# Splitting the matrix products of a second attention into products of 32 columns

## The chip, the cores and the metric

The kernel runs on one core of a Trainium2 chip. The metric is device time in microseconds (us) for one call. TensorE is PE in the profile (its weight loads are PEld), VectorE is DVE, ScalarE is ACT, GpSimd is POOL and the queue of the sync engine is SP.

## What is computed

Two transformer layers on a batch of 4 with 256 tokens of width 256. Layer 0 is a windowed cross attention and a mixture of experts. Layer 1 is a cross attention of 16 heads of width 16 over all 1601 keys, followed by a small feed-forward part. The change touches layer 1 alone:

```python
q = _qdq(x) @ _qdq(wq).T + bq                  # x: 4 x 256 x 256, normalised
kv = cond @ wkv.T + bkv                        # cond: 4 x 1601 x 256
k, v = jnp.split(kv, 2, axis=-1)               # 16 heads of 16
attn = jax.nn.softmax(jnp.einsum('bnhd,bmhd->bhnm', q, k) * scale, axis=-1)
o = jnp.einsum('bhnm,bmhd->bnhd', attn, v).reshape(B, N, C)
out = _qdq(o) @ _qdq(wp).T + bp
...
shared_out = relu(x @ W_up.T) @ W_down.T
y = shared_out + sum(rw) * (x @ W_expert)      # rw: softmax of the two best logits of x @ W_gate.T
```

`_qdq` rounds to 8 bits with one scale a row.

## The kernel before

The second attention is cut into 16 **quads**: for each of the 4 batches, four groups of 4 heads. A quad runs over 13 key tiles (12 of 128 keys and one of 65), so there are 16 x 13 = 208 **steps**. The order of the work is written out by hand: a table, `BESIDE`, says what runs beside each step, and all engines walk through the same table. PE does this in a step:

- `scores` (L1384): for each of the 4 heads one product of bf16, 99 rows of contraction, the 128 keys of the tile as the stationary operand (so 128 columns of TensorE), 256 queries moving. Then ACT takes the exponential (L1796), 128 x 1024 at once, and the semaphore `ex_rdy` tells PE.
- `weigh` (L1404): the value products of the step before. For each head the stationary operand is 17 columns (16 of the head and one of ones), the 256 columns of weights move in f32. The four heads write PSUM partitions 0, 32, 64 and 96 and on, so each stands on its own 32 columns of TensorE.
- `max_scores` (L1304): the scores of the next quad once more, from the side of the queries, in chunks of 400 or 401 keys, only to get each query's maximum. There are 32 chunks a quad, 2 or 3 beside most steps. DVE reduces each chunk (L2126). The chunks go through two PSUM banks, and PE waits for DVE (`mx_rdy`) before it writes a bank again.
- beside some steps, by the table: `keys` (L1108, f32, 400 keys moving, 2 products a chunk) and `values` (L1118, f32, 256 moving, 4 products for two key tiles) for the next batch, `turn_out` (L1413, f32 transposes of a quad's output), `shift` (L1363, eight transposes with 3 columns), the query projection `turn_xq` (L1261), `project_q` (L1270), `turn_q` (L1280), and for the batch before `tail`: `turn_o` (L1433), `project` (L1441), `turn_x` (L1450), `up` (L1462), `gate` (L1469), `down` (L1479) and `expert` (L1488).

An f32 product shows in the profile as two records of PEld and two of PE.

At the end of a quad DVE turns its 32 maxima into a shift (L2129 to L2137, a chain of five small operations), PE transposes it (`shift`), ACT copies it (L1774), and only then may the next quad's scores begin. POOL meanwhile splits the finished keys into three bf16 parts (L871, six stages of 12 operations).

In three quads, `QUARTERED = (1, 14, 15)`, the score and maxima products are already cut into four of 32 columns each, at partitions 0, 32, 64 and 96. In the other thirteen they are products of 128 columns.

PE runs `scores` of two heads, chunks of maxima, `scores` of the other two, chunks, `weigh`, and then what stands beside. `pace` spreads the chunks over the step's columns, also between the products of a `keys` or `values`.

Of the kernel before, what the change touches and what calls it, by code (L numbers as in the profile page):

```python
# [21 lines left out]
BF16 = mybir.dt.bfloat16  # L22
# [50 lines left out]
QUARTERED = (1, 14, 15)  # L73
# [138 lines left out]
def program(nc, x_in, ctx_in, ctx0_in, seg_in, ident_in, tabs_in, kk_in, ones_in, wkvc_in, wkr_in, wkrs_in,  # L212
# [3 lines left out]
    with ExitStack() as ctx:  # L216
# [709 lines left out]
        def _(pe):  # L926
# [176 lines left out]
            def keys(s, c, bnk, between=None):  # L1103
# [8 lines left out]
            def values(b, j, bnk, between=None):  # L1112
# [142 lines left out]
            def turn_xq(b):  # L1255
                bank7(xqT_ev, b + 1)
                pe.wait_ge(xq_rdy, b + 1)
                for i in range(2):
                    for c in range(FC):
                        at = (i * FC + c) * P  # L1260
                        last = nc.tensor.transpose(bank(7).bitcast(BF16)[:, at:at + P], xq[i][:, c * P:(c + 1) * P],  # L1261
                                                   identb[:, :])
                last.then_inc(xqT_mm, 1)

            def project_q(b):
                bank7(q1_rdy, b + 1)
                pe.wait_ge(xqT_ev, b + 1)
                for i in range(2):
                    for k in range(FC):
                        last = mm(bank(7)[:, i * D:(i + 1) * D], xqT2[:, i, k, :], wintT[:, 0, k, :], start=k == 0,  # L1270
                                  stop=k == FC - 1)
                last.then_inc(q1_mm, 1)
# [94 lines left out]
            def scores(quad, kt, first):  # L1367
# [49 lines left out]
            def tail(b, part, between):  # L1417
# [3 lines left out]
                take = bank7 if b + 1 < B else (lambda reader, value: None)  # L1421
                if b + 1 == B and part in ("turn_o", "turn_x"):
# [4 lines left out]
                if part == "turn_o":  # L1427
                    bank7(oiT_ev, b + 1)
                    pe.wait_ge(oi_rdy, b + 1)
                    for i in tiles:  # L1430
                        for c in range(FC):
                            at = (i * FC + c) * P
                            last = nc.tensor.transpose(bank(7).bitcast(BF16)[:, at:at + P],  # L1433
                                                       xq[i][:, c * P:(c + 1) * P], identb[:, :])
                    last.then_inc(oiT_mm, 1)
                elif part == "project":
                    bank7(wp_ev, b + 1)
                    pe.wait_ge(oiT_ev, b + 1)
                    for i in tiles:
                        for k in range(FC):  # L1440
                            last = mm(bank(7)[:, i * D:(i + 1) * D], xqT2[:, i, k, :], wintT[:, 1, k, :],  # L1441
                                      start=k == 0, stop=k == FC - 1)
# [10 lines left out]
                elif part == "up":  # L1453
# [4 lines left out]
                    for f in range(FC):  # L1458
                        for k in range(FC):
                            if f + k >= 1:  # L1460
                                between(4 * D)
                            last = mm(bank(at)[:, f * 2 * P:(f + 1) * 2 * P], wup[:, k, f * P:(f + 1) * P],  # L1462
                                      hT2[:, :, k, :], start=k == 0, stop=k == FC - 1)
                    last.then_inc(up_mm, 1)
                elif part == "gate":
                    take(lg1_rdy, b + 1)
                    for i in tiles:
                        for k in range(FC):
                            last = mm(bank(at)[:, i * E:(i + 1) * E], hT[i][:, k, :], wg[:, k, :], start=k == 0,  # L1469
                                      stop=k == FC - 1)  # L1470
                    last.then_inc(rt_mm, 1)
                elif part == "down":
                    take(d_rdy, b + 1)
                    pe.wait_ge(up_rdy, b + 1)
                    for i in tiles:
                        for k in range(FC):
                            if i + k >= 1:
                                between(4 * D)
                            last = mm(bank(at)[:, i * D:(i + 1) * D], upT[:, k, i * P:(i + 1) * P], wdn[:, k, :],  # L1479
                                      start=k == 0, stop=k == FC - 1)  # L1480
                    last.then_inc(d_mm, 1)
                elif part == "expert":
                    take(y_rdy, 2 * b + 2)
                    for i in tiles:
                        for k in range(FC):
                            if i + k >= 1:
                                between(4 * D)
                            last = mm(bank(at)[:, i * D:(i + 1) * D], hT[i][:, k, :], wex[:, k, :], start=k == 0,  # L1488
                                      stop=k == FC - 1)
                    last.then_inc(y_mm, 1)  # L1490

            def beside(jobs, between):
                for what, *a in jobs:
                    if what == "shift":
                        shift(*a)
                    elif what == "k":
# [4 lines left out]
                        keys(s, c, 7, between)  # L1501
                    elif what == "v":
# [4 lines left out]
                        values(b, j, 7, between)  # L1507
# [10 lines left out]
            for quad in range(QUADS + 2):  # L1518
                for kt in range(KT):
# [7 lines left out]
                    width = QUARTER if quad in QUARTERED else P  # L1527
# [18 lines left out]
                    while maxima:  # L1546
                        max_scores(*maxima.pop(0)[1:], width)
# [794 lines left out]
```

## Time and profile before

| | |
|---|---|
| median of 3 runs | 771.19 us (769.51 to 773.81) |
| span of the profiled execution | 776.8 us |
| second attention, first to last exponential | from 322.5 to 753.0 us |
| its last tail | 753.0 to 776.8 us |
| busy PE, DVE, ACT, POOL in the whole span | 709.2, 545.7, 385.8, 216.4 us |

The profiled execution is one run of its own, 5.6 us (0.7%) longer than the median. Busy time of PE counts from the first start to the modelled end of matmuls that overlap, so a PE that is always busy is not one that always streams. Where it matters the starts of neighbouring groups are to be compared. Quads are told apart in time by the start of their first exponential.

### The profile page before, as it was taken

Reading aid. Unit: us, or ns where it says so; the run is one execution under the profiler, and the core shown is the slowest. Engines: PE = TensorE matmul, PEld = TensorE weight load, DVE = VectorE, ACT = ScalarE, POOL = GpSimd, SP = SyncE. Lnnn points to the kernel's source line nnn. Section 1 sums busy time; section 2 is a strip of 40 time slices with the busy share of each in tenths; the row PEclk is TensorE's granted clock in tenths of the full one; section 3 lists DMA queues with packets and bytes.
Section 4 is the critical chain, followed back from the end, with each engine's and each line's share of the span. In section 5 each row is a group of like instructions: output and inputs, shape, how many; then the busy total and the mean of one; then the engine's idle time right before and its main releaser. Section 6 shows DMA issues by size and latency. Waiting matters only on the chain.

```text
span 776.8 us, 14424 instructions
## 1 busy us (share of the span) xinstructions
PE 709.2 (91%) x5641; PEld 421.0 (54%) x5643; DVE 545.7 (70%) x1200; ACT 385.8 (50%) x532; POOL 216.4 (28%) x212
## 2 busy tenths in 40 slices
PE   7999999988979896998898899999999999899986
PEld 4445767764858774345444445544545654345544
DVE  4977989553643516888878877877887777987814
ACT  2101443545534451356666574566665466664770
POOL 2398313131563125303405214003305002200000
PEclk9999999999999999899999999999999999999999
DMA  9900000204366858920882872902593900560000
GB/s 297 358 0 1 1 2 1 85 0 182 105 242 216 164 151 157 120 51 22 141 93 85 159 95 85 120 2 71 123 125 86 131 10 1 120 73 14 3 2 14
DMA packets 40366, 72.05 MB, mean 93 GB/s; under 512 B 6308, under 2 KB 27684, under 8 KB 39397
## 3 DMA queue, kind: packets, MB, share of 16 engines
q1 hardware_dynamic: 37416, 60.39, 37.0%
q0 software_dynamic: 2736, 9.07, 4.6%
q10 hardware_dynamic: 144, 1.64, 0.6%
q8 instruction: 47, 0.77, 0.5%
q14 instruction: 23, 0.19, 0.1%
HBM read 48.66 MB, written 22.42 MB: 92 GB/s over the span
## 4 chain that ended last, share of the span: by engine, by line
PE 55%; DVE 21%; issue 14%; POOL 4%; DMA 3%; ACT 3%; SPq 0%; POOLq 0%; DVEq 0%; ACTq 0%
PE ps L1304 11%; PE ps L1404 9%; PE ps L1384 7%; DVE small L2126 5%; PE ps L1118 5%; PE ps L1108 5%; PE ps L1218 2%; POOL r L790 2%; PE ps L1032 2%; PE ps L1075 2%; PE ps L1063 2%; DVE small L1936 1%; DVE r L1904 1%; DVE r L1911 1%; DVE r L1834 1%
## 5 line engine op out<-in xcount | busy, mean ns | idle before, releaser
L2126 DVE TENSOR_REDUCE small<-ps 128x1 f32<-128x400 f32 (+1 forms) x512 | 284.7, 572 | 86.8 <-PE ps L1304 77.7
L1796 ACT ACTIVATE r<-ps 128x1024 f32<-128x1024 f32 (+1 forms) x208 | 212.0, 1024 | 89.6 <-PE ps L1384 87.6
L1304 PE MATMUL ps<-r 96*128 96x400 bf16 (+3 forms) x689 | 172.9, 340 | 20.2 <-DVE small L2126 14.2
L1404 PE MATMUL ps<-r 128*17 128x256 f32 (+1 forms) x1664 | 130.0, 384 | 2.8 <-ACT r L1796 2.4
L1384 PE MATMUL ps<-r 99*128 99x256 bf16 (+3 forms) x1288 | 125.7, 272 | 0.4 <-ACT r L1774 0.4
L1304 PEld LDWEIGHTS ps<-r 96*128 96x128 bf16 (+1 forms) x689 | 49.9, 96 | 131.3 <-DVE small L2126 90.8
L1384 PEld LDWEIGHTS ps<-r 99*128 99x128 bf16 (+3 forms) x1288 | 83.6, 98 | 28.7 <-issue 4.2
L871 POOL TENSOR_TENSOR r<-r 128x401 bf16<-128x401 f32 (+3 forms) x72 | 66.4, 955 | 91.7 <-ACT r L1633 90.8
L1118 PE MATMUL ps<-wkvT,r 128*128 128x256 f32 (+1 forms) x208 | 55.1, 382 | 2.8 <-issue 2.3
L1404 PEld LDWEIGHTS ps<-r 128*17 128x17 f32 (+1 forms) x1664 | 29.8, 95 | 47.0 <-issue 35.2
L1108 PE MATMUL ps<-r,wkvT 128*128 128x400 f32 (+1 forms) x128 | 52.2, 504 | 1.4 <-DVE x L1942 1.0
L799 POOL TENSOR_TENSOR r<-r,small 128x1024 f32<-128x1024 f32 x16 | 30.1, 1901 | 67.3 <-DVE small L1937 67.3
L910 POOL TENSOR_TENSOR small<-small 128x2 f32<-128x2 f32 x4 | 2.8, 700 | 157.9 <-DVE small L2215 157.9
L790 POOL TENSOR_TENSOR r<-r 64x512 f32<-64x512 f32 x32 | 40.5, 1265 | 13.5 <-DVE r L1911 11.0
L1118 PEld LDWEIGHTS ps<-wkvT,r 128*128 128x128 f32 (+1 forms) x208 | 37.2, 187 | 11.0 <-issue 3.0
L1610 ACT ACTIVATE r<-r 128x1024 f32<-128x1024 f32 x16 | 16.1, 1048 | 48.9 <-DVE r L1927 48.9
L1644 ACT ACTIVATE r<-ps 128x512 f32<-128x512 f32 (+1 forms) x28 | 15.9, 567 | 48.8 <-PE ps L1118 36.1
L1218 PE MATMUL ps<-r 128*128 x120 | 31.2, 405 | 7.2 <-issue 5.6
L1632 ACT ACTIVATE r<-ps,bk 128x400 f32<-128x400 f32 (+1 forms) x32 | 19.1, 596 | 37.0 <-PE ps L1108 37.0
L1590 ACT ACTIVATE r<-ps 128x512 f32<-128x512 f32 x32 | 17.5, 595 | 39.2 <-PE ps L1048 39.2
L2045 DVE TENSOR_TENSOR r<-ps,r 128x256 f32<-128x256 f32 x20 | 8.5, 424 | 37.8 <-ACT r L1678 30.1
L1032 PEld LDWEIGHTS ps<-r 128*128 128x128 f32 x256 | 33.6, 192 | 1.8
(260 smaller groups left out, 985.8 us busy)
## 6 DMA issues: line engine op xcount, KB each, us to landing
r<-kscr SPq DMA_DIRECT2D x90, 200.1 KB, 8.8
kscr<-r SPq DMA_DIRECT2D x18, 400.2 KB, 3.6
r<-in_ctx_dram SPq DMA_DIRECT2D x3, 1601.0 KB
r<-xscr SPq DMA_DIRECT2D x14, 256.0 KB
yscr<-r SPq DMA_DIRECT2D x14, 256.0 KB, 3.4
xscr<-hT SPq DMA_DIRECT2D x1, 2432.0 KB, 22.2
kscr<-r POOLq DMA_DIRECT2D x6, 400.2 KB, 4.3
r<-qscr SPq DMA_DIRECT2D x18, 128.0 KB, 5.4
```

The lines of the kernel that those rows point to most:

```text
L790: nc.gpsimd.tensor_tensor(q, q, ropet[n % 2][at, :], ALU.add).then_inc(q_rdy, 1)
L799: nc.gpsimd.tensor_tensor(sm[t % 2][:, heads, :], sm[t % 2][:, heads, :], rec0[t % 2][:, heads].unsqueeze(2).to_broadcast([P, H // 2, K0]) ...
L871: last = nc.gpsimd.tensor_tensor(into[:, a:a + n], kf[s][:, a:a + n], of[:, a:a + n], ALU.subtract)
L1032: last = mm(bank(g)[:, k * K0:(k + 1) * K0], qf(h)[:, at], kf0[h % 2][:, b * K0:(b + 1) * K0], start=False, stop=True, skip_group_check=True)
L1108: last = mm(bank(bnk)[:, 0:n], wkvT[:, k, (s % 2) * P:(s % 2 + 1) * P], ctxT[:, k, a:a + n], start=k == 0, stop=k == FC - 1)
L1118: last = mm(bank(bnk)[0:n, (i % 2) * D:(i % 2 + 1) * D], ctxT[:, k, i * P:i * P + n], wkvT[:, k, D:2 * D], start=k == 0, stop=k == FC - 1)
L1218: last = mm(bank(2 + n % 2)[:, t * D:(t + 1) * D], xsT[:, t, k, :], gu[:, k, bass.ds(owners[n][t], D)], start=k == 0, stop=k == FC - 1)
L1304: last = mm(bank(ca % 2)[r:r + width, 0:m], qst[0:SROWS, h, q0 + r:q0 + r + width], kst[0:SROWS, s % 2, h % HALF, a:a + m], start=True, st ...
L1384: last = mm(bank(2 + 2 * (i % 2), 2)[r:z, k * LQ:(k + 1) * LQ], kst[0:SROWS + 3, s % 2, h % HALF, kt * P + r:kt * P + z], qst[0:SROWS + 3, ...
L1404: last = mm(bank(6)[32 * k:32 * k + VW, 0:LQ], vx[0:n, b % 2, kt, h, :], pr[i % 3][0:n, k * LQ:(k + 1) * LQ], start=kt == 0, stop=kt == KT ...
L1796: fn(pr[i % 3][0:n, :], bank(2 + 2 * (i % 2), 2)[0:n, :], ACT.Exp, scale=SCALE1)\
L2126: v.tensor_reduce(mxc[quad % 2][:, n:n + 1], bank(ca % 2)[:, 0:m], AX_X, ALU.max).then_inc(mx_rdy, 1)
```

## The change

Every product of 128 columns that runs beside the value products is cut into four of 32, at PSUM partitions 0, 32, 64 and 96. A tile of 65 keys is cut into 32, 32 and 1. This holds for scores and maxima in all quads, for `keys` and `values` of batches 2 and 3, for the bf16 transposes `turn_xq` and `turn_o`, for both projections, and for `up`, `gate`, `down` and `expert` of batches 0 to 2. The f32 transposes (`turn_out`, `turn_q`, `turn_x`) and everything of the last batch's tail keep 128 columns, as does what runs before step 0 of quad 0. Operands, data types, chunk order and all waits stay, and the instruction order of DVE, ACT, POOL and SP is the same.

```diff
-QUARTERED = (1, 14, 15)
...
+            def product(into, weights, moving, width, k=0, steps=1):
+                n = weights.shape[1]
+                for r in range(0, n, width):
+                    z = min(r + width, n)
+                    last = mm(into[r:z], weights[:, r:z], moving, start=k == 0, stop=k == steps - 1,
+                              skip_group_check=width < P)
+                return last
+
+            def turn(into, src, width):
+                for r in range(0, src.shape[1], width):
+                    last = nc.tensor.transpose(into[r:r + width], src[:, r:r + width], identb[:, :])
+                return last
...
-                    last = mm(bank(bnk)[:, 0:n], wkvT[:, k, (s % 2) * P:(s % 2 + 1) * P], ctxT[:, k, a:a + n],
-                              start=k == 0, stop=k == FC - 1)
+                    last = product(bank(bnk)[:, 0:n], wkvT[:, k, (s % 2) * P:(s % 2 + 1) * P], ctxT[:, k, a:a + n],
+                                   width, k, FC)
...
-                        last = mm(bank(bnk)[0:n, (i % 2) * D:(i % 2 + 1) * D], ctxT[:, k, i * P:i * P + n],
-                                  wkvT[:, k, D:2 * D], start=k == 0, stop=k == FC - 1)
+                        last = product(bank(bnk)[0:n, (i % 2) * D:(i % 2 + 1) * D], ctxT[:, k, i * P:i * P + n],
+                                       wkvT[:, k, D:2 * D], width, k, FC)
...
-                    width = QUARTER if quad in QUARTERED else P
-                    for r in range(0, n, width):
-                        z = min(r + width, n)
+                    for r in range(0, n, QUARTER):
+                        z = min(r + QUARTER, n)
...
+                width = QUARTER if b + 1 < B else P
...
-                            last = mm(bank(at)[:, f * 2 * P:(f + 1) * 2 * P], wup[:, k, f * P:(f + 1) * P],
-                                      hT2[:, :, k, :], start=k == 0, stop=k == FC - 1)
+                            last = product(bank(at)[:, f * 2 * P:(f + 1) * 2 * P], wup[:, k, f * P:(f + 1) * P],
+                                           hT2[:, :, k, :], width, k, FC)
...
-                        keys(s, c, 7, between)
+                        keys(s, c, 7, between, QUARTER)
...
-                        values(b, j, 7, between)
+                        values(b, j, 7, between, QUARTER)
...
-                            max_scores(*maxima.pop(0)[1:], width)
+                            max_scores(*maxima.pop(0)[1:], QUARTER)
```

PE in quad 10, steps 8 and 9, the second with a chunk of keys beside it. Before (the size is columns by moving columns; L1384 scores, L1404 value products, L1304 maxima, L1108 keys):

```order
L1384 MATMUL ps<-r 128x256 x4
L1404 MATMUL ps<-r 17x256 x4
L1304 MATMUL ps<-r 128x401
L1108 MATMUL ps<-r,wkvT 128x401
L1304 MATMUL ps<-r 128x400
L1108 MATMUL ps<-r,wkvT 128x401
L1304 MATMUL ps<-r 128x400
L1384 MATMUL ps<-r 128x256 x4
```

The same place after the change (L1397 scores, L1417 value products, L1318 maxima, L1107 keys):

```order
L1397 MATMUL ps<-r 32x256 x16
L1417 MATMUL ps<-r 17x256 x4
L1318 MATMUL ps<-r 32x401 x4
L1107 MATMUL ps<-r,wkvT 32x401 x4
L1318 MATMUL ps<-r 32x400 x4
L1107 MATMUL ps<-r,wkvT 32x401 x4
L1318 MATMUL ps<-r 32x400 x4
L1397 MATMUL ps<-r 32x256 x16
```

Nothing has moved. Each product of 128 columns stands there as four of 32, and the value products are no longer between products of another width.

PE in quad 10, step 2, where the output of the quad before is transposed. Before (L1413 is that transpose):

```order
L1404 MATMUL ps<-r 17x256 x4
L1304 MATMUL ps<-r 128x400
L1413 MATMUL ps<-ident,r 128x128 x2
L1304 MATMUL ps<-r 128x401
L1384 MATMUL ps<-r 128x256 x4
```

After (L1426 is the transpose):

```order
L1417 MATMUL ps<-r 17x256 x4
L1318 MATMUL ps<-r 32x400 x4
L1426 MATMUL ps<-ident,r 128x128 x2
L1318 MATMUL ps<-r 32x401 x4
L1397 MATMUL ps<-r 32x256 x16
```

Here the one pair of products that stays at 128 columns now stands between products of 32, where before it stood among its like.

## Rows read from the trace of the kernel before

**Rows 1.** The page's engines, and two of its costliest groups (busy, mean | idle before).

```profile
PE 709.2 (91%) x5641; PEld 421.0 (54%) x5643; DVE 545.7 (70%) x1200; ACT 385.8 (50%) x532; POOL 216.4 (28%) x212
...
L2126 DVE TENSOR_REDUCE small<-ps 128x1 f32<-128x400 f32 (+1 forms) x512 | 284.7, 572 | 86.8 <-PE ps L1304 77.7
L1796 ACT ACTIVATE r<-ps 128x1024 f32<-128x1024 f32 (+1 forms) x208 | 212.0, 1024 | 89.6 <-PE ps L1384 87.6
```

**Rows 2.** Timeline of PE in quad 11, scores at 128 columns: start, length.

```profile
654.35 0.63 PE L1404 MATMUL ps<-r 128*17 128x256 f32 x8
654.91 0.34 PE L1304 MATMUL ps<-r 96*128 96x401 bf16 x1
655.09 0.60 PE L1384 MATMUL ps<-r 99*128 99x256 bf16 x4
655.53 0.33 PE L1304 MATMUL ps<-r 96*128 96x400 bf16 x1
655.79 0.63 PE L1404 MATMUL ps<-r 128*17 128x256 f32 x8
```

**Rows 3.** Timeline of PE in quad 1, already cut to 32 columns.

```profile
363.97 0.61 PE L1404 MATMUL ps<-r 128*17 128x256 f32 x8
364.40 0.34 PE L1304 MATMUL ps<-r 96*32 96x400 bf16 x4
364.57 0.61 PE L1384 MATMUL ps<-r 99*32 99x256 bf16 x16
365.01 0.35 PE L1304 MATMUL ps<-r 96*32 96x400 bf16 x4
365.18 0.61 PE L1404 MATMUL ps<-r 128*17 128x256 f32 x8
```

**Rows 4.** Busy by stretch (PE PEld DVE ACT POOL, clock, DMA): quads 1, 14, 10, 12.

```profile
350.80:377.40 26.60, 22.18 (x444) 12.88 (x436) 22.65 (x45) 17.17 (x21) 14.28 (x15) 1.00 0.34 46
...
719.80:739.40 19.60, 18.31 (x422) 10.05 (x418) 16.05 (x36) 14.55 (x17) 0.00 (x0) 1.00 0.01 3
...
611.80:640.70 28.90, 28.77 (x233) 15.46 (x232) 20.92 (x44) 17.78 (x22) 0.00 (x0) 1.00 0.37 51
...
667.10:690.30 23.20, 22.04 (x204) 9.99 (x204) 21.15 (x52) 15.29 (x17) 0.00 (x0) 1.00 0.96 151
```

**Rows 5.** The same view, the thirteen quads of 128 columns together.

```profile
sum 370.70, PE 352.44 PEld 180.91 DVE 298.61 ACT 226.36 POOL 66.73; mean PE 27.11 PEld 13.92 DVE 22.97 ACT 17.41 POOL 5.13
```

**Rows 6.** Timeline of DVE: in quad 13 with idle time, in quad 1 without.

```profile
705.60 1.18 DVE L2126 TENSOR_REDUCE small<-ps 128x1 f32<-128x400 f32 x2 [0.26 <-PE ps L1304]
...
361.94 6.50 DVE L2126 TENSOR_REDUCE small<-ps 128x1 f32<-128x401 f32 x11
```

**Rows 7.** Timeline of PE in quad 10, a step with keys beside it.

```profile
631.08 0.62 PE L1404 MATMUL ps<-r 128*17 128x256 f32 x8
631.63 0.34 PE L1304 MATMUL ps<-r 96*128 96x401 bf16 x1
631.82 0.84 PE L1108 MATMUL ps<-r,wkvT 128*128 128x401 f32 x2
...
634.21 0.63 PE L1404 MATMUL ps<-r 128*17 128x256 f32 x8
```

**Rows 8.** Weight loads by shape (busy, mean ns).

```profile
L1384 PEld LDWEIGHTS ps<-r 99*128 99x128 bf16 x624 | 61.0, 98 | 22.1 <-issue 4.1 <-ACT r L1774 0.2
L1404 PEld LDWEIGHTS ps<-r 128*17 128x17 f32 x1536 | 27.6, 95 | 42.2 <-issue 34.1 <-ACT r L1796 6.2
L1108 PEld LDWEIGHTS ps<-r,wkvT 128*128 128x128 f32 x128 | 22.6, 192 | 11.7 <-issue 6.3 <-ACT r L1633 2.8
L1384 PEld LDWEIGHTS ps<-r 99*32 99x32 bf16 x600 | 16.6, 97 | 5.8 <-ACT r L1774 0.9 <-issue 0.2
L1063 PEld LDWEIGHTS ps<-r 128*64 128x64 f32 x64 | 3.3, 139 | 6.0 <-issue 5.0
```

**Rows 9.** Timeline of DVE, end of quad 3: one operation of the shift chain.

```profile
427.06 0.88 DVE L2136 CAST nst<-small 128x8 bf16<-128x8 f32 x1
```

More of the change, by code:

```diff
@@ L1100, in _, with keys @@
             far_ids(pe, found, general_tensor)
-            def keys(s, c, bnk, between=None):
+            def product(into, weights, moving, width, k=0, steps=1):
[9 more added lines that the diff above has]
+                return last
+            def keys(s, c, bnk, between=None, width=P):
                 a, n = CH[c]
@@ L1107, in keys, with values @@
                         between(4 * n)
-                    last = mm(bank(bnk)[:, 0:n], wkvT[:, k, (s % 2) * P:(s % 2 + 1) * P], ctxT[:, k, a:a + n],
-                              start=k == 0, stop=k == FC - 1)
+                    last = product(bank(bnk)[:, 0:n], wkvT[:, k, (s % 2) * P:(s % 2 + 1) * P], ctxT[:, k, a:a + n],
+                                   width, k, FC)
                 last.then_inc(k_mm, 1)
-            def values(b, j, bnk, between=None):
+            def values(b, j, bnk, between=None, width=P):
                 for i in range(2 * j, min(2 * j + 2, KT)):
@@ L1260, in turn_xq @@
                         at = (i * FC + c) * P
-                        last = nc.tensor.transpose(bank(7).bitcast(BF16)[:, at:at + P], xq[i][:, c * P:(c + 1) * P],
-                                                   identb[:, :])
+                        last = turn(bank(7).bitcast(BF16)[:, at:at + P], xq[i][:, c * P:(c + 1) * P],
+                                    P if b == 0 else QUARTER)
                 last.then_inc(xqT_mm, 1)
@@ L1269, in project_q @@
                     for k in range(FC):
-                        last = mm(bank(7)[:, i * D:(i + 1) * D], xqT2[:, i, k, :], wintT[:, 0, k, :], start=k == 0,
-                                  stop=k == FC - 1)
+                        last = product(bank(7)[:, i * D:(i + 1) * D], xqT2[:, i, k, :], wintT[:, 0, k, :],
+                                       P if b == 0 else QUARTER, k, FC)
                 last.then_inc(q1_mm, 1)
@@ L1440, in tail @@
                         for k in range(FC):
-                            last = mm(bank(7)[:, i * D:(i + 1) * D], xqT2[:, i, k, :], wintT[:, 1, k, :],
-                                      start=k == 0, stop=k == FC - 1)
+                            last = product(bank(7)[:, i * D:(i + 1) * D], xqT2[:, i, k, :], wintT[:, 1, k, :], width,
+                                           k, FC)
                     last.then_inc(wp_mm, 1)
@@ L1468, in tail @@
                         for k in range(FC):
-                            last = mm(bank(at)[:, i * E:(i + 1) * E], hT[i][:, k, :], wg[:, k, :], start=k == 0,
-                                      stop=k == FC - 1)
+                            last = product(bank(at)[:, i * E:(i + 1) * E], hT[i][:, k, :], wg[:, k, :], width, k, FC)
                     last.then_inc(rt_mm, 1)
@@ L1478, in tail @@
                                 between(4 * D)
-                            last = mm(bank(at)[:, i * D:(i + 1) * D], upT[:, k, i * P:(i + 1) * P], wdn[:, k, :],
-                                      start=k == 0, stop=k == FC - 1)
+                            last = product(bank(at)[:, i * D:(i + 1) * D], upT[:, k, i * P:(i + 1) * P], wdn[:, k, :],
+                                           width, k, FC)
                     last.then_inc(d_mm, 1)
@@ L1487, in tail @@
                                 between(4 * D)
-                            last = mm(bank(at)[:, i * D:(i + 1) * D], hT[i][:, k, :], wex[:, k, :], start=k == 0,
-                                      stop=k == FC - 1)
+                            last = product(bank(at)[:, i * D:(i + 1) * D], hT[i][:, k, :], wex[:, k, :], width, k, FC)
                     last.then_inc(y_mm, 1)
@@ L1546, in _ @@
                     while maxima:
-                        max_scores(*maxima.pop(0)[1:], width)
+                        max_scores(*maxima.pop(0)[1:], QUARTER)
         @block.scalar
```

4 lines of the change are left out of this document (1 added, 3 removed).

## The prediction

> **What bounds the kernel now.** I read the page's busy shares first: PE 91%, DVE 70%, ACT 50% of 776.8 us [rows 1]. A share of 91% is not yet a bound, so I next ask who waits for whom in the second attention. ACT's exponentials sat idle 89.6 us before they began, nearly all of it until a score product of PE, and DVE's maxima 86.8 us, 77.7 of them until a chunk of PE [rows 1]. Two engines wait for PE. PE itself shows almost no gap in its timeline, so the question is whether it streams. That is seen from the starts of neighbouring groups, not from lengths. In a plain step of quad 11 the value products start at 654.35 and again at 655.79, so the step takes 1.44 us [rows 2]. In quad 1, which already has the narrow form of scores and maxima, the same list of work goes from 363.97 to 365.18: 1.21 us [rows 3]. The moving columns are the same in both, so 0.23 us of each wide step is not work.
>
> Where it sits is in the same rows. Value products to the next group take 654.91 - 654.35 = 0.56 us wide and 0.43 narrow. A chunk of maxima to the value products takes 655.79 - 655.53 = 0.26 wide and 365.18 - 365.01 = 0.17 narrow. Chunk to scores and scores to chunk take 0.18 and 0.44 wide, 0.17 and 0.44 narrow [rows 2, 3]. So the price lies at the two passages between products of 128 and of 17 columns: 0.13 us out of the value products and 0.09 us into them, 0.22 in all, and 0.00 to 0.01 elsewhere. The Trainium skill has this as a rule (TensorEngine Tiling (Array Packing), Key Properties): changing the tiling mode drains TensorE, a mere change of tile does not. The rows above agree, 0.22 us for two changes.
>
> **The change part by part.** *What is taken away:* two passages in each step of 13 quads that were wide, 13 x 13 = 169 steps. At 0.22 us that is 37 us, the ceiling. The rest is asking in how many of these steps PE sets the end.
>
> *Plain steps.* From one exponential to the next (L1796) about 40 of the 169 take 1.44 us. In those PE is the bound: DVE idles 0.26 us until PE's chunk, for two reductions of 1.18 us [rows 6]. They become 1.22 us. 40 x 0.22 = 8.8 us.
>
> *Steps with f32 products beside them.* In the wide quads there are 23 with keys, 14 with values, and 12 with `up`, `gate`, `down` or `expert`, 49 in all. The keys step of quad 10 runs from 631.08 to 634.21, 3.13 us, and by the table three chunks for DVE stand beside it, 3 x 0.556 = 1.67 us of reductions [rows 1, 7]. PE is the bound there with room to spare. In some dozen others DVE has a rounding or a norm of the same table row to do and is as late as PE. So 37 x 0.2 = 7.4 us.
>
> *Steps with `turn_out`,* 13 of them: the f32 transposes stay wide and now stand between narrow products [second pair of order rows]. Two passages go, two come. 0. The same for `turn_q` and `turn_x`, 5 steps in these quads, which I have counted among no gains.
>
> *The other steps,* about 65: three chunks (a reduction takes 284.7 / 512 = 0.556 us of DVE [rows 1], three take 1.67, as long as the wide step), or a step in which DVE does the biases, scales and norms, or the end of a quad, where PE waits for the shift chain anyway. There a quicker PE waits for `mx_rdy` instead. Between 0 and 0.1 us each; I take 0.03, by the three-chunk steps, which last about 1.65 us in wide and narrow quads alike: 2 us. `shift` (3 columns) loses its two passages too, 13 x 0.2, but it stands in that wait, so it lies in these 2 us.
>
> *What the change adds:* four times the instructions for the same columns. In bf16 the price can be read. 16 narrow score products take 0.44 us from 364.57 to 365.01, four wide ones 0.44 us (655.09 to 655.53) [rows 2, 3]. For f32 with 32 columns and 400 columns moving there is no row. Bounds: from above, the four quarters of a pass load their weights one after the other and hide nothing; from below, the value products, which are f32, 17 columns, four at a time, and take 0.43 us for two passes of 256 in a narrow quad [rows 3], so 0.21 us a pass; a pass of 401 is in proportion 0.34 us, and the keys step, with four of them, 1.36 us longer than a plain one, fits that with its third chunk (3.13 against 1.44 + 1.36 + 0.17 = 2.97 [rows 7]). I take the lower end, 0, because the value products differ from the new ones in 15 columns and in nothing else that a row shows. A load of f32 takes 95 ns at 17 columns, 139 at 64 and 192 at 128 [rows 8], so a quarter's own load gets shorter, and a pass of 256 columns lasts over 0.2 us. Perhaps 0.2 us come back in each of the three `gate` steps, whose 8 loads of 192 ns outlast 8 moving columns: 0.5 us.
>
> There is a rule that speaks against the change. For the bf16 weights the trace shows 98 ns for a load of 128 columns and 97 ns for one of 32 [rows 8], so a quarter costs as long a load as the whole. The Trainium skill gives the reason (TensorE: Matmul & The Clock Gate, Weight-path perf modes): the fast weight load is only taken for 128 columns, and the tiling page has column tiling and fast load exclude each other. What decides is whether four loads overlap. Their busy time is 16.6 us for 600 loads, 0.111 us for each four, against 61.0 / 624 = 0.098 for a whole one [rows 8]. They overlap, and a head's 0.107 us of moving covers it nearly. If they did not, a head would cost 4 x 97 = 388 ns instead of some 108, which rows 3 exclude.
>
> *Sum.* 8.8 + 7.4 + 0 + 2 + 0.5 = 18.7 us. From that goes what DVE loses as its slack goes. In the wide quads DVE is busy 298.6 of 370.7 us, 81% [rows 5]; taking 18.7 away makes it 85%, which is just what narrow quad 1 shows, 22.65 / 26.60 [rows 4]. Narrow quad 14 has 16.05 / 19.60, 82%. A step with DVE late is followed by a plain one that used to absorb it in its 0.26 us of idle, and no longer does. I take a tenth off: 17 us. A check from the other side: a quad can gain 13 x 0.22 less the 0.22 of its `turn_out`, 2.6 us. Quad 12, with DVE at 91% (21.15 / 23.20), has nothing to give. Quad 10, at 72% (20.92 / 28.90), should show nearly all of it [rows 4]. If all but quad 12 did, the gain would be 12 x 2.6 = 31 us, the upper bound I use.
>
> Before, the profiled execution spans 776.8 us and the median is 771.2. I take the 17 us off either: 759.8 us for the span, **754.2 us** for the median.
>
> **The rivals.**
> *VectorE absorbs it.* With PE quicker, DVE is the bound in all steps but those with f32 products. For it: 81% on average is high, three-chunk steps gain nothing, and while POOL splits keys DVE's small operations take five times as long (0.88 us for an 8-element cast [rows 9]), so the quads with POOL busy end in a DVE chain. Against it: quad 1, with all of that, still has runs of 1.21 us steps. It leaves 7.4 us: 763.8 us.
> *Narrow f32 products do not overlap.* Keys, values and the tail make 272 f32 passes in these quads (96 of 400 columns, 176 of 256). If the four quarters of a pass go one after the other by their loads, at 95 to 139 ns each [rows 8], a pass takes 0.38 to 0.56 us instead of 0.34 or 0.21, that is 34 to 82 us more over all, less the 17 gained elsewhere: 788 to 836 us, slower. It turns into a loss from 0.06 us a pass. For it: no row has this shape. Against it: the value products overlap four at a time in f32.
> *The instructions do not come fast enough.* PE runs 444 products in quad 1 instead of some 230, and after the change it does in all quads, also where DMA is busy 0.9 of the time, as in quad 12 (0.96; in quad 14 it is 0.01, in quad 1 0.34 [rows 4]). If PE ran dry once for 1 us with each of the 20 or so blocks of instructions in the busy quads, the gain would be gone: 774 us or more. No row shows such a gap in quad 1.
> *The change does nothing where it should,* since passages between bf16 and f32, not between widths, cost the time. Rows 3 speak against it: narrow bf16 and f32 alternate there for nothing. It would give 771 us.
>
> **How the numbers follow.** Forecast (gain of 9 to 31 us) 0.80; VectorE absorbs it 0.10; f32 products do not overlap 0.05; instructions 0.03; nothing happens 0.02. A measurement of this kernel can tell some 0.5%, 3.9 us, from no change. Faster by more: 0.80 and nearly all of the 0.10, reduced for the case that less than 3.9 us are left: 0.87. Within it: 0.06. Slower: 0.07. The range leaves out the slower cases and the outer tenth of the forecast: from 747 us (24 us gained) to 764 us (the VectorE case).
>
> **What would show it right or wrong.** Plain steps at 1.22 us in quads 10 and 11, with value products to the next chunk 0.43 us; the keys step of quad 10 at 2.9 us; quads 4, 8 and 10 shorter by some 2.5 us, quad 12 by less than 1; DVE's idle time before L2126 smaller by 10 us or more, PE's waits for DVE larger. Wrong, if a pass of narrow f32 keys takes over 0.36 us, if PE shows gaps that no engine released, or if the granted clock, 1.00 in all of rows 4, which is the level of 2.4 GHz, falls in the narrow stretches.

## The result and the profile after

The kernel became slower. The median is 807.62 us (805.48 to 811.59, 4 runs) against 770.35 us (768.08 to 773.81) for the kernel before in the same comparison, a ratio of 1.047 (1.041 to 1.053). The forecast was 754.2 us, with 747 to 764 as its range. The profiled execution spans 807.6 us, against 776.8 us before.

The page of the kernel after, first its engines, then its DMA queue of instructions, and the groups that answer to [rows 1] (busy, mean | idle before):

```profile
PE 696.2 (86%) x9906; PEld 449.0 (56%) x9906; DVE 546.8 (68%) x1200; ACT 385.0 (48%) x532; POOL 217.5 (27%) x212
...
q8 instruction: 80, 1.31, 0.7%
...
L2136 DVE TENSOR_REDUCE small<-ps 128x1 f32<-128x400 f32 (+1 forms) x512 | 284.5, 572 | 120.7 <-PE ps L1318 113.6
L1806 ACT ACTIVATE r<-ps 128x1024 f32<-128x1024 f32 (+1 forms) x208 | 211.3, 1024 | 112.5 <-PE ps L1397 111.5
```

The same line of the page before:

```profile
q8 instruction: 47, 0.77, 0.5%
```

The products and weight loads of PE number 19812 after and 11284 before, 248 and 240 for each packet of this queue. It grows with PE's instructions, and another instruction queue keeps its 23 packets, so it is taken here for the queue that brings PE its instructions, in blocks of 16 KB (1.31 MB / 80).

PE is busy 13 us less (696.2 against 709.2) than before, as the narrower form promised, yet ACT and DVE wait 23 and 34 us longer for it. The page shows PE's busy share falling from 91 to 86%: PE has become an engine that stands still. What it waits for is in the waits of the second attention, 314 to 784 us (engine and line, waited for, total, times, longest). "Issue" is time without a releaser:

```profile
PEld ps L1397 <- issue: 27.4, 26, 7.2
...
PEld ps L1318 <- issue: 21.9, 62, 8.2
PE ps L1397 <- issue: 21.6, 6, 7.0
...
PE ps L1107 <- issue: 11.3, 3, 4.9
PE ps L1318 <- issue: 7.8, 1, 7.8
```

Before, no wait of PE's products on "issue" is among the sixty largest in this stretch, and the longest single one of its weight loads is 2.9 us. Now single ones are 7 to 8 us long. Four of the ten gaps over 2 us, in the timeline of PE after:

```profile
329.45 1.04 PE L1397 MATMUL ps<-r 99*32 99x256 bf16 x15 [6.80 <-issue]
...
455.02 0.82 PE L1397 MATMUL ps<-r 99*32 99x256 bf16 x9 [6.95 <-issue]
...
651.17 0.60 PE L1397 MATMUL ps<-r 99*32 99x256 bf16 x13 [2.22 <-issue]
...
715.35 0.52 PE L1318 MATMUL ps<-r 96*32 96x400 bf16 x3 [7.82 <-issue]
```

The others are 4.85, 2.32, 2.85, 3.64, 2.29 and 2.38 us. Together they make 42.1 us. They lie in seven quads: 0, 2, 4, 6, 8, 10 and 12. The first row is telling: 15 of a step's 16 score products stand after the gap and one before it, and no semaphore of the program stands between the products of a head.

What goes on around the last gap is in the view by stretch of the kernel after (columns as in [rows 4]):

```profile
704.00:708.00 4.00, 3.51 (x93) 1.98 (x86) 3.51 (x7) 3.24 (x4) 0.00 (x0) 1.00 1.02 120
708.00:710.00 2.00, 0.00 (x0) 0.00 (x0) 0.00 (x0) 0.00 (x0) 0.00 (x0) 1.00 1.11 125
710.00:712.00 2.00, 0.00 (x0) 0.00 (x0) 0.00 (x0) 0.00 (x0) 0.00 (x0) 0.89 1.07 120
712.00:714.00 2.00, 0.00 (x0) 0.00 (x0) 0.00 (x0) 0.00 (x0) 0.00 (x0) 0.50 1.02 119
714.00:716.00 2.00, 0.65 (x12) 0.56 (x15) 0.09 (x1) 0.00 (x0) 0.00 (x0) 0.50 1.03 122
716.00:718.00 2.00, 2.00 (x40) 1.65 (x35) 1.72 (x4) 0.05 (x1) 0.00 (x0) 0.50 0.38 53
```

Every engine is idle while DMA is full. The granted clock falls to 0.50 (1.2 GHz) during the gap, and still stands there when PE works again. Of DMA, these are the queues of three stretches of the kernel after, 697 to 712, 712 to 712.1 and 716 to 740 us (packets, MB, share; then issues, KB each, us to landing):

```profile
q1 hardware_dynamic: 737, 1.91, 103.7%
r<-kscr SPq DMA_DIRECT2D x11, 200.1 KB, 11.0
...
q8 instruction: 1, 0.02, 110.4%
q1 hardware_dynamic: 4, 0.01, 95.0%
...
q1 hardware_dynamic: 45, 0.09, 2.8%
q8 instruction: 5, 0.08, 1.5%
```

In the third stretch, with DMA free, a block of instructions arrives every 4 to 6 us. In the first, with twelve key-stack transfers in the queue (`stack_quad`: six for each of two quads, 200 KB each), none arrives for 15 us. The next comes at 712.04 and PE is running again at 715.35.

All ten gaps end 2.2 to 3.5 us after such a packet begins. Six of them (2.32 to 7.82 us, 32.4 together) stand under a DMA share of 1.0 or more and begin 10 to 13 us after the first of a quad pair's twelve transfers is issued. The other four (2.85, 2.29, 2.38 and 2.22 us) lie where DMA is nearly free again. Two stretches of the kernel after show how this comes about, the second being the third of these gaps:

```profile
597.00:604.00 7.00, 6.83 (x125) 3.90 (x115) 5.82 (x15) 4.16 (x6) 0.00 (x0) 1.00 1.09 98
...
604.10:606.40 2.30, 0.00 (x0) 0.00 (x0) 0.82 (x4) 0.85 (x2) 0.70 (x1) 1.00 0.00 0
```

DMA is full until just before the gap. The block before it began at 594.23, the next at 603.25, as DMA comes free, and PE is back 3.22 us later. The other three are alike: the awaited block begins within 1 us of the end of a full stretch, 9.0 to 11.5 us after the one before. So all ten have one pattern. In nine of them PE stops 9.0 to 12.3 us after the start of the block before the awaited one; in quad 0, ahead of which PE still has wide work, after 18.9 us. The traffic need not be the key stack's: before the gap shown it is the queries' (`r<-qscr`, six transfers of 128 KB).

So much is a coincidence in time; the experiments are there to make it a cause.

Where the 13 wide quads stand, from first exponential to first exponential: before 370.7 us, after 409.6. The six without a gap, 3, 5, 7, 9, 11 and 13, went from 175.9 to 169.6 us, and the seven with gaps from 194.8 to 240.0 us. Quads 1, 14 and 15 together changed by 0.4 us.

### The profile page after: what moved, and what is told of

Its sections match the earlier page's. It is cut to its first block, busy times and chain, and to the rows that moved or that the text cites. A ratio compares the mean times of both kernels' runs of the same rounds, so it can differ in the third digit from the quotient of the medians.

```text
span 807.6 us, 22952 instructions
## 1 busy us (share of the span) xinstructions
PE 696.2 (86%) x9906; PEld 449.0 (56%) x9906; DVE 546.8 (68%) x1200; ACT 385.0 (48%) x532; POOL 217.5 (27%) x212
## 3 DMA queue, kind: packets, MB, share of 16 engines
q8 instruction: 80, 1.31, 0.7%
## 4 chain that ended last, share of the span: by engine, by line
PE 48%; DVE 22%; issue 18%; ACT 4%; POOL 4%; DMA 3%; SPq 0%; POOLq 0%; DVEq 0%; ACTq 0%
PE ps L1107 12%; PE ps L1318 8%; PE ps L1417 7%; PE ps L1397 7%; DVE small L2136 6%; PE ps L1232 2%; POOL r L789 2%; PE ps L1031 2%; PE ps L1074 2%; PE ps L1062 2%; ACT r L1806 1%; DVE small L1946 1%; DVE r L1914 1%; DVE r L1921 1%; DVE r L1844 1%
## 5 line engine op out<-in xcount | busy, mean ns | idle before, releaser
L1318 PE MATMUL ps<-r 96*32 96x400 bf16 (+3 forms) x1952 | 198.2, 346 | 28.3 <-DVE small L2136 16.1
L1397 PE MATMUL ps<-r 99*32 99x256 bf16 (+1 forms) x3264 | 140.6, 279 | 22.0 <-issue 21.6
L1417 PE MATMUL ps<-r 128*17 128x256 f32 (+1 forms) x1664 | 139.2, 393 | 7.2 <-ACT r L1806 4.1
L1397 PEld LDWEIGHTS ps<-r 99*32 99x32 bf16 (+1 forms) x3264 | 97.4, 98 | 50.2 <-issue 27.4
L1318 PEld LDWEIGHTS ps<-r 96*32 96x32 bf16 (+1 forms) x1952 | 63.6, 97 | 102.4 <-DVE small L2136 55.5
L1107 PE MATMUL ps<-r,wkvT 128*32 128x400 f32 (+3 forms) x416 | 56.0, 507 | 10.1 <-issue 8.5
L1107 PE MATMUL ps<-wkvT,r 128*32 128x256 f32 (+1 forms) x512 | 59.1, 400 | 4.0 <-issue 2.8
L1417 PEld LDWEIGHTS ps<-r 128*17 128x17 f32 (+1 forms) x1664 | 47.5, 100 | 24.9 <-ACT r L1806 14.2
L1107 PEld LDWEIGHTS ps<-wkvT,r 128*32 128x32 f32 (+1 forms) x512 | 34.7, 131 | 17.4 <-issue 4.1
L1031 PE MATMUL ps<-r 128*128 128x128 f32 x256 | 33.7, 275 | 0.0
L1107 PEld LDWEIGHTS ps<-r,wkvT 128*32 128x32 f32 (+1 forms) x416 | 18.0, 116 | 27.1 <-issue 15.1
```

Source lines behind the costliest of these rows:

```text
L1031: last = mm(bank(g)[:, k * K0:(k + 1) * K0], qf(h)[:, at], kf0[h % 2][:, b * K0:(b + 1) * K0], start=False, stop=True, skip_group_check=True)
L1107: last = mm(into[r:z], weights[:, r:z], moving, start=k == 0, stop=k == steps - 1, skip_group_check=width < P)
L1318: last = mm(bank(ca % 2)[r:r + width, 0:m], qst[0:SROWS, h, q0 + r:q0 + r + width], kst[0:SROWS, s % 2, h % HALF, a:a + m], start=True, st ...
L1417: last = mm(bank(6)[32 * k:32 * k + VW, 0:LQ], vx[0:n, b % 2, kt, h, :], pr[i % 3][0:n, k * LQ:(k + 1) * LQ], start=kt == 0, stop=kt == KT ...
```

## The experiments

Each ratio is against the kernel before on the same chip, with its 95% interval.

**Scores and maxima alone.** The kernel before, with all quads in its own list. The other products keep 128 columns.

```diff
-QUARTERED = (1, 14, 15)
+QUARTERED = tuple(range(16))
```

> The kernel before, with scores and maxima of all 16 quads in products of 32 columns and everything else (keys, values, projections, tail) still of 128. Theory supply (PE's blocks of instructions arrive late behind the key-stack transfers, PE stands still with no releaser, its clock then falls): most of the added instructions are these, 5216 score and maxima products against 1977, so long gaps without a releaser stay near the key-stack transfers, and the time is 785 to 815 us. Theory narrow f32 (keys, values and tail products in f32 at 32 columns are what costs): without them no such gaps, and the time is 755 to 768 us.

Measured: 812.87 us, 1.060 (1.055 to 1.066). The gaps are there without any narrow f32 product; two of them in the timeline of PE:

```profile
322.28 1.04 PE L1384 MATMUL ps<-r 99*32 99x256 bf16 x15 [6.87 <-issue]
...
396.73 0.27 PE L1363 MATMUL ps<-identb,nst 128*3 128x128 bf16 x1 [3.43 <-issue]
```

There are five gaps over 2 us, 24.3 us together, against ten and 42.1. So narrow keys and values are not needed for the gaps, though the gaps are fewer without them. The kernel is as slow as the one after all the same, because its other products pay: the keys step of quad 10 takes 3.55 us here, against 3.13 before [rows 7] and 2.92 in the kernel after. A wide f32 product among narrow ones pays the passages that the full change saves.

**Few bytes in the key stack.** The kernel after, where from quad 4 on each of the twelve transfers brings 16 of the 1601 keys. The scores of these quads use what an earlier quad left there as keys for the rest, and nothing else changes.

```diff
+                if quad >= 4:
+                    eng.dma_start(kst[g * DH:(g + 1) * DH, s % 2, heads, 0:16],
+                                  kscr[s % 2, j].rearrange("(h d) k -> d h k", d=DH)[:, heads, 0:16])\
+                        .then_inc(stacked(quad)[0], 16)
+                    continue
```

> The changed kernel, with the key-stack transfers of quads 4 to 15 left as 16 of 1601 keys each: as many transfers, waits and semaphores, but 1% of the bytes, so the scores from quad 4 on are of other keys and the output is not the reference's. Theory supply: the gaps of 2 to 8 us in PE that nothing releases vanish from quad 2 on (only that of quad 0 stays), the clock stays at 1.00 there, the time is 760 to 772 us. Theory width (products of 32 columns are slow or lower the clock by themselves): nothing changes, 800 to 812 us.

Measured: 762.13 us, 0.990 (0.984 to 0.995), 45 us less than the kernel after. One gap without a releaser is left in PE's products, in quad 0, when the stacks of quads 2 and 3, which keep their size, are brought:

```profile
332.87 1.04 PE L1402 MATMUL ps<-r 99*32 99x256 bf16 x15 [6.60 <-issue]
```

The number of instructions is that of the kernel after, and so is the number of transfers. It takes the bytes to make the gaps, the four with DMA nearly free among them.

**The same in the kernel before,** as a control.

> The kernel before with the same edit (key-stack transfers of quads 4 to 15 of 16 keys each, scores of other keys from quad 4 on). It has no such gap, so theory supply expects no change, 767 to 773 us. If the transfers slow something else as well, the time falls here too, and that much of any gain in the twin of the changed kernel is not the gaps.

Measured: 767.7 us, 1.000 (0.996 to 1.003). For a wide PE the bytes of the stacks from quad 4 on cost nothing.

**One transfer at a time.** The kernel after, where each key-stack transfer waits for the one before it.

```diff
             for g, j in enumerate(STACK_K):
+                if g >= 1 and quad >= 2:
+                    eng.wait_ge(stacked(quad)[0], stacked(quad)[1] - 96 + 16 * g)
                 eng.dma_start(kst[g * DH:(g + 1) * DH, s % 2, heads],
```

> The changed kernel with the same transfers and bytes, but in the key stacks of quads 2 to 15 each of the six transfers is issued only when the one before has landed. Theory supply by queue length: a block of instructions then has at most one transfer ahead of it, the gaps shrink below 2 us, the clock stays up, and the time is 752 to 768 us. If it is the bytes as such, whatever their queue, the gaps stay: 790 to 812 us. Theory width: 800 to 812 us.

Measured: 776.79 us, 1.013 (1.006 to 1.020), between the two ranges of the expectation. All bytes and all instructions are there, and no wait of PE's products on "issue" over 0.4 us. Instead, which the expectation had not foreseen, the keys come late and PE waits for them, 22.5 us in five waits. The three longest in its timeline:

```profile
389.28 0.53 PE L1320 MATMUL ps<-r 96*32 96x401 bf16 x4 [10.17 <-DMA r<-kscr]
...
567.79 0.35 PE L1320 MATMUL ps<-r 96*32 96x401 bf16 x4 [3.23 <-DMA r<-kscr]
...
682.39 0.53 PE L1320 MATMUL ps<-r 96*32 96x401 bf16 x4 [7.73 <-DMA r<-kscr]
```

**In pairs, and in threes.** The same waits, but only after each second or each third transfer, and one for the whole quad at its end. Pairs were also put into the kernel before.

```diff
+                if g and g % 3 == 0 and quad >= 2:          # 2 for pairs
+                    eng.wait_ge(stacked(quad)[0], stacked(quad)[1] - 96 + 16 * g)
                 eng.dma_start(kst[g * DH:(g + 1) * DH, s % 2, heads],
...
+            if quad >= 2:
+                eng.wait_ge(*stacked(quad))
```

> The changed kernel, where the key stacks of quads 2 to 15 issue two transfers and wait for both before the next two. One at a time took some 6 us each, so that quad 3's, 8's and 12's maxima waited for their keys (9.3, 3.2 and 7.4 us) and nothing else stood in PE's way. In pairs the stacks should land in time. Theory supply: no gap without a releaser over 1 us, no late keys, clock 1.00 nearly throughout, 752 to 760 us, which is faster than both kernels. Theory bytes (any busy transfer delays instructions): gaps come back, 770 to 800 us.

> The same with three transfers at a time. Theory supply by queue length: the wait of a block of instructions grows with the transfers ahead of it, so gaps of 0 to 2 us may show; 752 to 765 us. If the length of the queue is without effect it is as with pairs.

> The kernel before with the pairs of the other run. It has few instructions on PE, so both theories expect the time of the kernel before, 766 to 772 us. If it falls as well, pacing is worth something without narrow products.

Measured: pairs 762.31 us, 0.988 (0.983 to 0.993); threes **759.62 us, 0.983 (0.977 to 0.989)**; pairs in the kernel before 771.44 us, 1.002 (0.999 to 1.005). With pairs one gap of 1.47 us is left, in quad 9, and 6.2 us of late keys, so that run missed its expectation on both and in its time. The waits of PE in the kernel with threes, 314 to 735 us:

```profile
PEld ps L1322 <- issue: 12.6, 60, 0.6
...
PE ps L1401 <- issue: 4.2, 3, 2.1
PEld ps L1322 <- DMA r<-kscr: 4.4, 2, 3.1
PE ps L1322 <- DMA r<-kscr: 3.4, 2, 2.6
```

Of 42 us of gaps 4 are left, and 3.4 us of late keys have come. A key-stack transfer lands 5.2 us after its issue in the median, against 9.7 in the kernel after: the same bytes, but never many in the queue.

**Narrow only where no key stack is brought.** The kernel after with all its products at 128 columns in quads 0, 2, 3, 4, 6, 8, 10 and 12.

```diff
+CALM = (1, 5, 7, 9, 11, 13, 14, 15)
...
+                wide[0] = QUARTER if quad in CALM else P
...
-                            max_scores(*maxima.pop(0)[1:], QUARTER)
+                            max_scores(*maxima.pop(0)[1:], wide[0])
```

> The changed kernel with 32 columns only in quads 1, 5, 7, 9, 11, 13, 14 and 15, where no key stack is under way for most of the quad; the other eight quads and all that stands beside them keep 128 columns. Theory supply: no long gap; quads 5, 7, 9, 11 and 13 gain what they gained in the changed kernel (2.1, 0.5, 1.9, 0.8, 2.1 us), together 7 us: 760 to 766 us. Theory width: these quads lose as the others do, 775 to 790 us.

Measured: 765.21 us, 0.993 (0.990 to 0.997), with no wait of PE's products on "issue" over 0.4 us. Quads 5, 7, 9, 11 and 13 last 29.5, 27.7, 28.8, 25.5 and 27.4 us, 138.9 together, as in the kernel after (138.4); before they last 145.7.

**Threes for even quads, pairs for odd ones.**

> The changed kernel, with the stack of each even quad from 2 on in threes and that of each odd quad in pairs (always waiting for all before the next). Pairs everywhere left quad 4's keys 3.5 us late, threes everywhere left two gaps without a releaser (quads 5 and 9). Theory supply by queue length: at most one of the two is left, 754 to 760 us, the fastest yet. If the gaps are a matter of chance it is as threes, 757 to 762 us.

Measured: 759.24 us, 0.985 (0.980 to 0.990), gaps of 1.9 and 1.3 us, again in quads 5 and 9, and late keys of 2.6 us. Neither gap went, where queue length would have left at most one, and the time is no better than with threes. It lies in both ranges of the expectation.

**Scores and maxima alone, with threes.** The first experiment with the waits of the sixth.

> Scores and maxima of all quads at 32 columns, keys, values, projections and tail at 128, key stacks in threes. It shows what the f32 parts are worth when nothing stalls. Each wide product between narrow ones costs its passages: in the run with scores alone a step with keys took 3.58 to 3.73 us against 3.12 with all narrow and 3.33 with all wide, a step with values 4.2 against 3.4 and 3.5. 23 x 0.5 and 14 x 0.8 us over the all-narrow 760 us: 780 to 786 us. If the f32 parts are worth nothing: 758 to 764 us.

Measured: 782.89 us, 1.018 (1.012 to 1.024), no gap over 1 us without a releaser. Against threes with everything narrow this is 3.5% more, some 27 us: what wide keys, values, projections and tail products cost when they stand among narrow ones. The step times in the expectation set different steps side by side; for the same step, the keys step of quad 10, they are 3.55 here, 3.13 before and 2.92 with all narrow. The half change is worse than either whole.

**Making a gap where none is.** Quads 14 and 15 are narrow in the kernel before and have no DMA beside them (0.01 [rows 4]). If a long queue starves a narrow PE, adding the queue there must make a gap. The first try moved the bytes of twelve stacks from DRAM to DRAM when quad 14 begins, beside narrow products and, in a twin, beside wide ones.

```diff
+            sp.wait_ge(sc_mm, KT * 14 + 1)
+            for i in range(12):
+                sp.dma_start(spare[i], kscr[1, STACK_K[i % 6]].rearrange("(h d) k -> d h k", d=DH)[:, 0:4])\
+                    .then_inc(ld_vo, 16)
             store(B - 1)
```

> The kernel before, where quad 14 has 32 columns and no traffic, with twelve transfers of 200 KB of the key stack's pattern added at the start of quad 14, from memory to a spare piece of memory that nobody reads. Theory supply: the gap is provoked here, 3 to 8 us without a releaser in quad 14 or 15, and the clock falls behind it: 774 to 784 us. Theory width, or any cause in the operands of quads 0 to 12: no gap, 766 to 772 us.

> The same added traffic, with quads 14 and 15 at 128 columns. Its own cost without traffic is 0.22 us a step at most, 24 steps, 3 to 5 us over the kernel before. Theory supply: few instructions, so no gap: 770 to 776 us. If it is the traffic alone that stops PE: a gap as in the narrow twin, 778 to 788 us.

Measured: 770.58 us, 1.000 (0.996 to 1.003), and with quads 14 and 15 wide 772.62 us, 1.006 (1.002 to 1.009). No gap in either. The expectation for the narrow one was missed, and its stretches show why the test was not the one intended:

```profile
715.00:720.00 5.00, 4.99 (x122) 2.82 (x114) 4.86 (x12) 3.21 (x4) 0.00 (x0) 1.00 0.95 252
...
725.00:730.00 5.00, 4.59 (x105) 2.77 (x101) 4.03 (x11) 3.70 (x4) 0.00 (x0) 1.00 0.01 3
```

From DRAM to DRAM this traffic ran at up to 252 GB/s, counted as the profile counts it, and had ended by 725 us, some 10 us after it began. A block of instructions came through it at 718.0 us, 10.8 after the one before. The key stack, DRAM to SBUF, runs at some 120 and keeps the queue full for 20. So the test was repeated with the real transfers, into the half of the stack that quads 12 and 13 have finished with:

```diff
+            sp.wait_ge(sc_mm, KT * 14 + 1)
+            for heads in (slice(0, 4), slice(4, 8)):
+                for g, j in enumerate(STACK_K):
+                    sp.dma_start(kst[g * DH:(g + 1) * DH, 0, heads],
+                                 kscr[0, j].rearrange("(h d) k -> d h k", d=DH)[:, heads]).then_inc(ld_vo, 16)
             store(B - 1)
```

> The kernel before, with the twelve key-stack transfers issued once more, in the real form (99 rows of 1601 keys of four heads each from DRAM to SBUF, into the half that quads 12 and 13 have finished with), when quad 14 begins. Quads 14 and 15 are narrow here and normally have no DMA traffic. The result is unchanged. Late instructions (a narrow PE whose next block of instructions comes late behind a long queue of such transfers): the traffic runs for some 20 us at 120 to 130 GB/s, and PE stands still for 2 to 8 us in quad 14 or 15 with no releaser; 773 to 783 us. Narrow products alone or the amount of traffic alone: no gap, 770 to 772 us.

> As the run beside it, but with quads 14 and 15 in products of 128 columns (narrow only in quad 1), so PE needs half as many instructions in the same time. Late instructions: no gap, or one under 1 us; the width alone costs some 2 to 4 us in these two quads: 771 to 775 us. If the queue of transfers alone stops PE, whatever the width, the gap is as long as in the narrow twin: 775 us or more.

Measured: narrow 777.47 us, 1.011 (1.006 to 1.017); wide 773.49 us, 1.004 (1.000 to 1.008), both as late instructions would have it. Quad 14 of the narrow one by the view of a stretch, and the gap in its PE timeline:

```profile
709.20:736.60 27.40, 20.41 (x422) 11.60 (x418) 16.04 (x36) 14.54 (x17) 0.00 (x0) 0.88 0.70 92
...
718.26 0.34 PE L1310 MATMUL ps<-r 96*32 96x400 bf16 x1
724.30 0.52 PE L1310 MATMUL ps<-r 96*32 96x400 bf16 x3 [5.70 <-issue]
```

Quad 14 of the wide one:

```profile
715.60:736.90 21.30, 20.60 (x192) 8.92 (x191) 15.94 (x36) 14.52 (x16) 0.00 (x0) 1.00 0.88 117
```

The narrow quad had lasted 19.60 us with DMA at 0.01 [rows 4]. With the stacks beside it it lasts 27.40, with a gap of 5.70 between two products of the same chunk and the clock down to 0.88. The wide one, under a DMA share of 0.88, keeps its clock and has no gap. In the narrow run blocks of instructions begin at 704.1 and then at 721.0 us, 16.9 us apart, and PE stops at 718.6 and goes on at 724.3. In the wide one they begin at 710.5 and 734.1 us, 23.6 us apart, and PE does not stop: the instructions that it has last longer.

## Why the prediction was wrong

**The bound and the passages: right.** PE was the bound, and the passages between 128 and 17 columns cost what [rows 2, 3] said. Plain steps went from 1.44 to 1.22 us. The timeline of PE after, in quad 11:

```profile
683.53 0.61 PE L1417 MATMUL ps<-r 128*17 128x256 f32 x8
683.96 0.35 PE L1318 MATMUL ps<-r 96*32 96x400 bf16 x4
684.13 0.62 PE L1397 MATMUL ps<-r 99*32 99x256 bf16 x16
684.57 0.35 PE L1318 MATMUL ps<-r 96*32 96x400 bf16 x4
684.75 0.61 PE L1417 MATMUL ps<-r 128*17 128x256 f32 x8
```

The step takes 684.75 - 683.53 = 1.22 us, and value products to the next chunk take 0.43 as in quad 1. The rule of the Trainium skill (TensorEngine Tiling (Array Packing), Key Properties), that a change of tiling mode drains TensorE and a change of tile does not, agrees with this, and with the 3.55 us of the keys step that keeps wide f32 products among narrow ones.

**Narrow f32 products: right that they overlap.** The keys step of quad 10, whose start and end answer to [rows 7], after:

```profile
657.49 0.63 PE L1417 MATMUL ps<-r 128*17 128x256 f32 x8
657.94 0.36 PE L1318 MATMUL ps<-r 96*32 96x401 bf16 x4
658.11 0.86 PE L1107 MATMUL ps<-r,wkvT 128*32 128x401 f32 x8
658.78 0.35 PE L1318 MATMUL ps<-r 96*32 96x400 bf16 x4
...
660.41 0.62 PE L1417 MATMUL ps<-r 128*17 128x256 f32 x8
```

Two passes of 401 columns take 658.78 - 658.11 = 0.67 us, 0.34 a pass as taken. The step takes 2.92 us instead of 3.13: the 2.9 of the prediction. That rival falls.

**The sum: right to about 3 us.** In the kernel with threes, taking quads 5 and 9, which have its two gaps of some 2 us, from the kernel after, the thirteen quads last 356.4 us against 370.7. That is 14.3 us, with 3.4 us of late keys still in it, so 14 to 18, where the sum was 17. At the median 10.9 us of it are left (759.62 against 770.56), with the gaps still in. How it spreads over the quads was less well foreseen: with threes quads 4, 8 and 10 are shorter by 0.5, 0.8 and 1.9 us, where some 2.5 had been forecast for each, and quad 12 by 1.3, where less than 1 had been. That the total came out so near is in part luck. DVE's idle time before its maxima fell to 73.2 us in that kernel, from 86.8 [rows 1]. PE's waits for DVE, which the prediction expected to grow, went from 13.0 to 14.9 us before the products of maxima, but from 87.4 to 49.6 before their loads, so that sign missed. "VectorE absorbs it", a gain of 7.4, falls as well.

**The step that failed: "What the change adds: four times the instructions", priced at nothing.** The duration of a narrow product was read correctly, but an instruction has a second price, that of bringing it. The 0 was read off quads 1 and 14, at DMA shares of 0.34 and 0.01 [rows 4]. Neither has a key stack being brought when PE is narrow; the seven quads with gaps have one. The rival "The instructions do not come fast enough" named the mechanism and even quad 12, the busy one, and then gave it 0.03 on the ground that quad 1 showed no gap. Its price was also too low. It took 1 us a block for 20 blocks, and it came out as ten gaps of 2.2 to 7.8 us, 42.1 us together, against a gain of 17. The control in quads 14 and 15 shows both halves of the condition: narrow without the queue no gap, the queue without narrow no gap, the two together 5.70 us.

The trace of before held a sign of it, ahead of the stretch that the prediction reads. PE of the kernel before, some 15 us before the first exponential of quad 0, with its products at 128 columns:

```profile
305.98 0.65 PE L1118 MATMUL ps<-wkvT,r 128*65 128x256 f32 x2 [1.78 <-issue]
...
309.50 0.51 PE L1304 MATMUL ps<-r 96*128 96x400 bf16 x1 [1.79 <-issue]
```

DMA has a share of 1.05 there from 300 to 308 us, no block of instructions begins between 279.6 and 306.0 us, and the granted clock is at 0.50 from 310 to 315 us. The second gap ends 3.5 us after that block, as the narrow ones do; the first ends just before it. So the wide form may run short as well, later than the narrow one. Other profiled runs that are wide there have blocks up to 28 us apart and no such gap, and no run tested these two.

**The clock: the failure's second price.** The prediction named a falling clock as a sign of error, and it fell. In quad 12, 23.2 us before and 30.8 after, the gap is 7.82 us. The thirteen quads after are 409.6 - 356.4 = 53.2 us longer than they are without the gaps, so beyond the gaps' 42.1 us some 11 us are left. That is a remainder, but the clock accounts for about as much. PE was busy for 23.6 us at 0.50 behind the gaps of these quads, and there a chunk takes 0.33 us to the next group (455.43 to 455.76) instead of 0.17. Half of the 23.6, some 12 us, is then an estimate of the price. From 714 to 718 us the rows above show PE back at work at 0.50; the mean granted clock of the span went from 0.989 to 0.964.

**The account.** 370.7 us, less 14.3 for the passages, plus 42.1 of gaps, plus 11.1 behind them, is 409.6 us: 38.9 more in these quads. The 11.1 is the remainder, so this sum closes by itself; what bears it out is the 12 us estimated from the clock, and that the medians differ by 37.3 us.

**What stays open.** Why gaps of about 2 us in quads 5 and 9 outlast the threes was not found; they too come with 11.6 and 9.6 us between two blocks. The trace shows when a block of instructions is transferred, not when it was asked for. Whether the request stands behind the data packets or is itself made late was not told apart; nor how many instructions PE holds ahead, beyond that narrow products used them up in 9 to 12 us and wide ones lasted 23.6 us in one run.

## What to carry to other kernels

Cutting products so that all share one tile shape is worth its drain, here 0.22 us a step, but it multiplies the instructions, and these come through DMA too. Before such a change, look for stretches where a long run of queued transfers fills DMA, and judge the new instruction rate there, not in a quiet stretch where the new form already runs. Where the two meet, keep the transfer queue short: waiting after every third transfer turned 1.047 into 0.983, while waiting after every single one made the data late.

## What the runs showed of the hardware

- With twelve queued transfers of 200 KB, which fill DMA at about 120 GB/s for 20 us, a narrow PE stood still for 2.3 to 7.8 us six times, and four times more for 2.2 to 2.9 us as DMA came free. Twelve transfers of the same bytes from DRAM to DRAM, done in 10 us, did not do it, though DMA showed a share of 0.95; a block of instructions came through 5.5 us after they began.
- A block of instructions is 16 KB. It came every 4 to 6 us to a narrow PE with DMA free, and not at all for 15 us with it full. From the start of its packet to PE's return it took 2.2 to 3.5 us in all ten gaps.
- The granted clock fell to 0.50 within a gap of 7.8 us in which PE did nothing at all, and was still at 0.50 in the stretch from 716 to 718 us, when PE had been back since 715.35. A narrow chunk takes 0.33 us to the next group at 0.50, and 0.17 at 1.00.
- A load of 32 columns in f32 took 110 to 118 ns against 190 for 128, so four quarters load for longer than the whole, and still cost PE no time: a pass of 401 columns takes 0.34 us.
